# A four-layer chain on one core: scalar steps of GpSimd in a two-operation form, and the blank rows of two stacks cleared earlier

**Profile.** How to read it: one execution, slowest core, us unless ns; L and a number is a source line. 1 busy time by engine, 2 the same in 40 slices (tenths; PEclk the granted TensorE clock), 3 DMA queues, 4 the chain that set the end, 5 groups by cost and what they waited for, 6 DMA issues and landing times.

```text
span 528.1 us, 10669 instructions
## 1 busy us (share of the span) xinstructions
PE 497.2 (94%) x4158; PEld 276.1 (52%) x4158; DVE 375.3 (71%) x717; ACT 357.0 (68%) x687; POOL 128.3 (24%) x104
## 2 busy tenths in 40 slices
PE   5899999999999999899899999999999989788997
PEld 2576676665343433343333433334584466655785
DVE  1566765567768999688799999933546655948996
ACT  2788888988434888576688877898465626437442
POOL 4010000121643899991215000000072000000000
PEclk9999999999999999999999999999999999989999
DMA  8900000000004300005350000005000000000011
GB/s 273 410 10 2 1 3 1 2 2 2 0 0 69 53 1 2 1 2 85 62 95 2 1 2 2 1 1 210 0 2 1 2 1 2 0 0 1 0 42 40
DMA packets 5522, 18.31 MB, mean 35 GB/s; under 512 B 1632, under 2 KB 1760, under 8 KB 5088
## 3 DMA queue, kind: packets, MB, share of 16 engines
q1 hardware_dynamic: 5472, 17.63, 11.8%
HBM read 11.86 MB, written 1.05 MB: 24 GB/s over the span
## 4 chain that ended last, share of the span: by engine, by line
PE 70%; POOL 12%; ACT 6%; DVE 5%; SPq 3%; issue 2%; DMA 1%; POOLq 0%; ACTq 0%; DVEq 0%
PE ps L459 61%; PE ps L615 7%; POOL r_tab L1860 4%; POOL x L1862 4%; SPq L515 3%; POOL stkr L1811 1%; POOL stk3r L1811 1%; PE ps L805 1%; ACT r_p L1135 1%; ACT r_p L1137 1%; DVE r_p L1666 1%; DVE hidlo L1750 1%; ACT r_p L1321 1%; DMA xt<-in_xT 1%; DVE r_prt L1670 1%
## 5 line engine op out<-in xcount | busy, mean ns | idle before, releaser
L1477 DVE TENSOR_REDUCE mx<-ps 128x2 f32<-128x1024 f32 x128 | 154.9, 1222 | 18.9 <-PE ps L459 17.7
L1321 ACT ACTIVATE r_p<-ps 128x512 f32<-128x512 f32 x256 | 140.4, 598 | 41.1 <-PE ps L459 36.9
L459 PE MATMUL ps<-r_p,r_v 128*32 128x256 f32 (+3 forms) x1344 | 93.7, 364 | 0.7 <-ACT r_o L1325 0.5
L459 PE MATMUL ps<-stkr 48*128 48x512 f32 (+1 forms) x384 | 85.6, 452 | 4.2 <-DMA stkr<-nhi 1.8
L1547 DVE CUSTOM_DVE_ANT_0 r_p<-ps,r_tab 128x209 f32<-128x209 f32 (+1 forms) x128 | 45.0, 401 | 31.6 <-PE ps L459 31.6
L459 PEld LDWEIGHTS ps<-stkr 48*128 48x128 f32 (+1 forms) x384 | 35.4, 184 | 53.2 <-ACT r_p L1321 23.8
L1163 ACT ACTIVATE r_p<-r_p,mx 128x209 f32<-128x209 f32 (+1 forms) x128 | 57.4, 486 | 7.0 <-DVE mx L1547 6.6
L459 PEld LDWEIGHTS ps<-r_p,r_v 128*32 128x32 f32 (+3 forms) x1344 | 28.1, 108 | 49.3 <-ACT r_p L1321 23.1
L615 PE MATMUL ps<-cst,r_p 128*95 128x128 f32 (+2 forms) x320 | 43.8, 276 | 1.5 <-ACT r_p L1171 1.0
L615 PEld LDWEIGHTS ps<-cst,r_p 128*95 128x95 f32 (+2 forms) x320 | 35.9, 148 | 17.7 <-issue 8.5
L1171 ACT ACTIVATE r_p<-ps 95x512 f32<-95x512 f32 (+2 forms) x48 | 28.2, 588 | 9.0 <-PE ps L615 8.8
(11 more groups left out here) (209 smaller groups left out, 795.8 us busy)
## 6 DMA issues: line engine op xcount, KB each, us to landing
r_tab<-in_tab SPq DMA_DIRECT2D x4, 836.0 KB, 13.3
r_tab<-in_w SPq DMA_DIRECT2D x1, 2688.0 KB, 9.9
stkr<-nhi SPq DMA_DIRECT2D x32, 64.0 KB, 2.4
cst<-in_cst SPq DMA_DIRECT2D x1, 1252.5 KB, 18.1
r_tab<-in_tab SPq DMA_DIRECT2D x2, 532.0 KB, 6.4
r_tab<-in_tab SPq DMA_DIRECT2D x1, 1064.0 KB, 9.9
xt<-in_xT SPq DMA_DIRECT2D x4, 256.0 KB, 6.5
stkr<-nlo SPq DMA_DIRECT2D x16, 64.0 KB, 2.3
```

The source lines that it names most:

```text
L459: return nc.tensor.matmul(out, lhsT, rhs, start=start, stop=stop, **kw)
L1321: nc.scalar.activation(pa2[:, u % 12, :], ps[:, l2_bank(u), :], ACT.Exp).then_inc(sem("exp2"), 1)
L1477: v.tensor_reduce(mx[:, o:o + 2], ps[:, bank:bank + 2, :], AXIS.X, ALU.max).then_inc(sem("p1" if i % 8 < 7 else "p8"), 1)
```

**Timings so far.**

- runs: 529.9, 530.53, 534.08 us; median 530.53
- profiled execution: span 528.1 us, first to last instruction; its time as a run is not listed beside the three
- busy: TensorE 497.2, VectorE 375.3, ACT 357.0, GpSimd 128.3 us
- TensorE's granted clock, mean: 0.997 of 2.4 GHz
- attention loop: about 150 to 348 us

**Computes.**

```python
x = _L0_conv_ref(x, ...)   # neighbourhood attention 7x7, 8 heads, gate, residual, layer norm
x = _L1_conv_ref(x, ...)   # depthwise 3x3 convolution without its centre, plus x
x = _L2_conv_ref(x, ...)   # global attention, 8 heads, keys and values reflect-padded by 3, gamma * out + x
x = _L3_conv_ref(x, ...)   # Fourier mixer, linear attention and a feed-forward part, with layer norms
```

```python
out = jax.lax.conv_general_dilated(x, k_hwio, window_strides=(1, 1), padding='SAME', ..., feature_group_count=ch)
return out + x
...
energy = jnp.einsum('bhdq,bhdk->bhqk', q, k)
attn = jax.nn.softmax(energy, axis=-1)
out = jnp.einsum('bhdk,bhqk->bhdq', v, attn)
```

**Modification.** Every `tensor_scalar` of GpSimd that had one operation and no second (`None`) gets a second one that multiplies by the constant 1.0: those of kd, of the taps in `rest1`, of x2g and of the constants for the fourth layer. `blank(3)` moves from behind the convolution to behind `normalised0(7)`, ahead of the residual L1865, with a wait for og0 in front and one for the last clearing behind. `blank(2)` moves from behind the convolution to behind `weighted(0)`, ahead of `norm0b`, with a wait for vsc in front and one for the last clearing behind. Since all clearings are now ahead of the copies, SP waits for 4 of them for block 1 and for 12 for blocks 2 and 3.

```diff
--- before.py
+++ after.py
@@ -504,7 +504,7 @@
 
             for b in range(1, NB):
                 sp.wait_ge(sem("nlo"), b)
-                sp.wait_ge(sem("blank"), 4 * b)
+                sp.wait_ge(sem("blank"), 4 if b == 1 else 12)
                 for head in range(HG):
                     pr, e = head // 2, head % 2
                     for a in range(2):
@@ -1779,7 +1779,7 @@
             pool.wait_ge(sem("in_id"), 16)
             pool.wait_ge(sem("in_vec"), 16)
             for k, i in enumerate(PE_TAPS):
-                g.tensor_scalar(kd[:, k, :], ident, vv(f"kc{i}"), None, ALU.mult).then_inc(sem("kd"), 1)
+                g.tensor_scalar(kd[:, k, :], ident, vv(f"kc{i}"), 1.0, ALU.mult, ALU.mult).then_inc(sem("kd"), 1)
 
             for t in range(2, 4):
                 pool.wait_ge(sem(f"in_x{t}"), 16)
@@ -1824,6 +1824,9 @@
             pool.wait_ge(sem("x2_ready"), 2)
             for i in range(4, 8):
                 normalised0(i)
+            pool.wait_ge(sem("og0"), 8)
+            blank(3)
+            pool.wait_ge(sem("blank"), blanks[0])
 
             def weighted(img):
                 pool.wait_ge(sem("vev2"), img + 1)
@@ -1857,7 +1860,7 @@
                     w = tapped[:, TOK * (j % 2):TOK * (j % 2 + 1)].rearrange("p (r c) -> p r c", c=W)
                     if j > 1:
                         pool.wait_ge(sem("tapped"), 2 * j - 2)
-                    g.tensor_scalar(w, src[i], vv(f"kc{i}"), None, ALU.mult).then_inc(sem("tapped"), 1)
+                    g.tensor_scalar(w, src[i], vv(f"kc{i}"), 1.0, ALU.mult, ALU.mult).then_inc(sem("tapped"), 1)
                     pool.wait_ge(sem("tapped"), 2 * j + 1)
                     g.tensor_tensor(dst, dst if j else src[4], w, ALU.add).then_inc(sem("x2b" if i == 8 else "tapped"), 1)
 
@@ -1865,13 +1868,13 @@
             g.tensor_tensor(x2[:, TOK:T], x2[:, TOK:T], xt[:, TOK:T], ALU.add).then_inc(sem("y0"), 2)
             natural(1)
             weighted(0)
+            pool.wait_ge(sem("vsc"), 1)
+            blank(2)
+            pool.wait_ge(sem("blank"), blanks[0])
             norm0b()
             pool.wait_ge(sem("lnout"), 4)
             rest1()
             pool.wait_ge(sem("x2b"), 1)
-            blank(2)
-            blank(3)
-            pool.wait_ge(sem("blank"), blanks[0])
             natural(2)
             weighted(1)
             natural(3)
@@ -1879,14 +1882,14 @@
             pool.wait_ge(sem("pv2"), PERIODS // 2)
             pool.wait_ge(sem("gb2"), 1)
             for t in range(NT):
-                g.tensor_scalar(x2[:, tile(t)], x2[:, tile(t)], gb2, None, ALU.add).then_inc(sem("x2g"), 1)
+                g.tensor_scalar(x2[:, tile(t)], x2[:, tile(t)], gb2, 1.0, ALU.add, ALU.mult).then_inc(sem("x2g"), 1)
 
             pool.wait_ge(sem("stk2_3"), 24 * 16)
             for a, b in enumerate(("bk3", "bv3")):
-                g.tensor_scalar(cbs[:, 128 * a:128 * a + 128], cc("cenhead"), vv(b), None, ALU.mult).then_inc(sem("kpre"), 1)
-            g.tensor_scalar(mlv, cc("kvmask"), vv("lvb"), None, ALU.mult).then_inc(sem("kpre"), 1)
-            g.tensor_scalar(mlg, cc("kvmask"), vv("lvg"), None, ALU.mult).then_inc(sem("kpre"), 1)
-            g.tensor_scalar(lkbn, vv("lkbc"), float(TOK), None, ALU.mult).then_inc(sem("kpre"), 1)
+                g.tensor_scalar(cbs[:, 128 * a:128 * a + 128], cc("cenhead"), vv(b), 1.0, ALU.mult, ALU.mult).then_inc(sem("kpre"), 1)
+            g.tensor_scalar(mlv, cc("kvmask"), vv("lvb"), 1.0, ALU.mult, ALU.mult).then_inc(sem("kpre"), 1)
+            g.tensor_scalar(mlg, cc("kvmask"), vv("lvg"), 1.0, ALU.mult, ALU.mult).then_inc(sem("kpre"), 1)
+            g.tensor_scalar(lkbn, vv("lkbc"), float(TOK), 1.0, ALU.mult, ALU.mult).then_inc(sem("kpre"), 1)
             pool.wait_ge(sem("kpre"), 5)
             pool.wait_ge(sem("in_w3"), 16)
             g.tensor_tensor(kg1, mlg, ww(r_tab, W3A, "lkg"), ALU.mult).then_inc(sem("kpre"), 1)
```

**Outcome.** Run time went down by 0.53%.

The first measurement gave 529.75 us for the changed kernel beside 533.2 for the kernel before (medians of 20 executions each). The ratio, taken without the executions that lie more than 1.5% above their kernel's fastest (five of the changed kernel's 20), is 0.9947 with an interval of 0.9921 to 0.9972: 0.5% faster, a small gain but clear of the scatter. The forecast was 2.07 us (0.4%) off the 530.53 us shown then; the kernel before came out higher this time, the changed one inside the forecast's range.

The account below looks back on a forecast made before the run. TensorE, busy for 94%, was taken as the bound, with GpSimd costing only TensorE's waits: 1.36 + 1.40 - 0.69 = 2.07 us off the median of 530.53 gave 528.4 us, range 526.8 to 531.2.

Parts of the forecast that it names:

- The form's price: GpSimd's L1860 tap product: 2.85 us falls to 1.20 with a second operation, the eight taps from 42.2 us to 29.0.
- The first stall: TensorE's wait for the convolution before the second image's projection (period 44): 1.36 us, to vanish whole.
- The second: TensorE's 1.75 us wait for stack 2's copies: to vanish, but 1.40 us gained because VectorE has little room.
- The give-back: Short loop stretches behind the stalls, possibly lost with them: 0.45 and a guessed 0.1, 0.55 us in the lower bound.
- The front wait: Stack 3's clearings ahead of L1865 delay it and TensorE's `centre` by 0.69 us, counted in full as a loss.
- Covered: Stack 2's clearings (2.2 us to spare), `natural(3)`, the other scalar steps and SP's changed wait: no effect on the time.
- The sum: Over the whole kernel: 1.36 + 1.40 - 0.69 = 2.07 us gained.
- The base: Time the gain was taken off: the median of three runs, 530.53 us, 2.4 us above the profiled span of 528.1.
- the first rival: L1860 stays at 2.85 us; only the moved clearings gain, 0.7 us, giving 529.8 us; chance 0.13.

Follow-up runs that it names:

- e5_forms: Kernel before with different forms of the scalar product in its taps: one operation 2.85 us, two operations 1.12 to 1.21 us, a product of two tensors 1.90 us.
- e11_others_only: Kernel before with the two-operation form in kd, x2g and the constants, not in the taps: ratio 1.0027, 529.16 us at mean clock 0.997.
- e3_blank2_ahead: Changed kernel with only `blank(3)` moved back behind the convolution: ratio 0.9899 to the kernel before.
- e6_front_three: Changed kernel with three clearings of stack 3 ahead of the residual, the fourth behind `weighted(0)`: ratio 0.9923 to the kernel before, 526.56 us at mean clock 0.997.
- e4_front_doubled: Changed kernel with stack 3's rows cleared twice ahead of the residual, SP waiting for 16 clearings: ratio 1.0161 to the kernel before, 540.74 to 542.32 us.
- e10_taps_only: Kernel before with the two-operation form in the eight taps alone: ratio 0.9957, mean 526.73 us at mean clock 0.997.
- e9_before_again: Kernel before, unchanged, traced again with a fall of the clock: first two stretches 27.27 us, 24.04 in the first trace.
- e1_form_alone: Changed kernel with the moves of the clearings undone, keeping the two-operation form everywhere: ratio 0.9936 to the kernel before, 526.81 us in one execution at mean clock 0.997.

**Why the prediction came out right, point by point.**

**The form's price** held: 1.12 us, for 1.20 taken from L1850, and the taps 28.4 us, for 29.0. That L1850 with its two columns could stand for a column and a constant, and that the form and not the stride made L1860 slow, is what the taps of `e5_forms` show. The rule of the Trainium skill ("GPSIMD Engine Reference", Elementwise — side-by-side cycle accounting), that one or two operations cost the same, is contradicted by the measured 2.85 beside 1.12.

**The first stall** held: 1.43 us by the stretches, for 1.36. **The second** came out at 1.71 against the first trace and 1.28 against that of `e11_others_only`, for 1.40. I had taken VectorE's start as the limit, because VectorE is busy for 10.7 of 11.2 us. That was wrong: in both traces the gain is nearly the whole of TensorE's wait (1.71 of 1.75, 1.28 of 1.3). For the trace that I had read from 1.40 was too small, and that it lies between the two values is luck. **The give-back** that I feared, up to 0.55, was not the first stall's: the short stretch of 10.80 behind it stands unchanged (10.78 to 10.81) in every trace without the stall, so it follows the projection and the values. Behind the second stall 0.20 is given back (11.23 for 11.03), where I had guessed 0.1. The give-back stayed out of the sum and only widened the range.

**The front wait** was found, and where it would stand; its size is 0.53 us (`centre` behind a gap of 0.63 in place of 0.10), for 0.69. The wait for the last clearing cost 0.13, not 0.22, and the clearings started sooner behind `normalised0`. Measured from the first clearing of stack 1, the first turn stood at 30.91 us before (136.14 to 167.05) and 31.46 after (135.10 to 166.56): all of it goes through. Over the traces that stretch is 31.45 to 31.48 us in the four with the front wait of the change, and 30.91 to 30.96 in eight without it (the ninth, of `e3_blank2_ahead`, had a fall of the clock in it). `e6_front_three` and `e4_front_doubled` show the same with the dose taken away and raised.

**Covered**, as said: stack 2's clearings (2.77 us to spare, for 2.2), `natural(3)`, the other scalar steps (`e11_others_only`), SP's changed wait.

**The sum** at a steady clock: 1.43 + 1.71 - 0.55 = 2.6 by the first trace, 1.52 + 1.28 - 0.55 = 2.2 by that of `e11_others_only`, 2.1 by the executions of equal clock, 2.07 forecast. The ratio over the executions, 0.9947, is 2.8 us of 533.2, with an interval of 1.5 to 4.2 that holds them all.

**The base** was less sound than the difference. In all executions whose span is listed the time is 1.7 to 1.9 us above it, so the profiled execution, with its span of 528.1, goes with the run of 529.9 and not with the median of 530.53, from which I took the difference. From 529.9 the forecast for a steady clock is 527.8; the four executions of the changed kernel at 0.997 in the first measurement took 527.25 in the mean. The total proves little by itself: the measured 529.75 lies in the range, but it also is what the first rival, a form that is no faster, gave (529.8). What separates them is L1863 at 1.12 us, the two waits that are gone, and the variants.

**What the prediction didn't see:** the moved clearings, half of the change, only cost here. With the form in the taps they cure nothing that is left, and their front wait takes 0.3 to 0.6 us (executions of equal clock) or 0.55 (traces). I had priced the parts as one sum, each stall by the edit nearest to it, and had not asked what the form alone would do to the second stall; the pitch of 3.62 us in my own text was enough to tell: convolution at 207, clearings at 222, copy at 223. The kernel with `blank(3)` behind the convolution, or with three of its clearings ahead, is the better version by its trace, which has no front wait, and so is the kernel with the form alone. The ratios (0.9899, 0.9952 and 0.9923, and 0.9936 for the form alone, beside 0.9947 and 0.9936 for the changed kernel) do not separate them.

**To carry to other kernels.**

Price a slow helper engine by the waits at its joints: 22.8 us of products and 14.8 of clearings in the chain were worth 2.8 to 3.1 us. A gap on an idle engine is cover only up to its length: 7.37 us of work in a gap of 7.01 became TensorE's wait, while 5.51 us did not. Where two edits work on one chain, work out each alone; the second may have nothing left to cure and still bring its cost.

**What the runs showed that I had not expected.**

A scalar step of GpSimd with one operation took 2.5 times as long as with two (2.85 and 1.12 us for 128x1024), though the second operation, a product with 1.0, does nothing.

A fall of the clock can hide a stall. In the changed kernel's trace TensorE ran at half speed (0.50 in 175 to 185 us) just after gaps of 0.92 and 0.20 us at 171 to 173 (the kernel before has the same two, and held its clock in the first trace), and the two stretches cost 3.6 us (15.67 + 12.00, beside 12.82 + 11.22 in `e10_taps_only`). In the kernel before, such a fall was almost free in the loop, 0.3 us net (`e9_before_again`), since the stalls behind it took it up. With the waits removed the loop feels the fall in full: from the first turn to the last it took 180.9 us in the changed kernel's trace, and 177.4 in that of `e10_taps_only`.

What decides whether the clock falls stays open. Of the executions timed beside the variants, those with the two-operation taps had a mean clock of 0.99 or more in 47 of 64 (five kernels, `e4_front_doubled` with its long wait left out), those with the one-operation taps in 38 of 113 (three kernels), though the fall near 175 us begins before the first tap. The early kd is not what makes the difference (`e11_others_only`, 4 of 12). But a mean clock doesn't say where the clock fell: all traces have a fall near 460 us too, of different depth, and `e1_form_alone` and `e10_taps_only`, both at 0.990, have no other. By place, the fall at 170 to 190 us stands in all five traces with a wait in front of `centre` and in two of the nine without one. That the front wait brings it on is not shown: eight of 60 executions of the kernels with that wait had a mean of 0.997 (36 of 141 of the others).
